# Attention and expert layer on one core: the negated row maximum moved from a matmul into free lines of the key and query tiles, and another order of the first microseconds

### Which function is being tuned?

```python
h = x + _positional_encoding(s, d, x.dtype)[None, :, :]
q = (h @ Wq + bq).reshape(b, s, H, DH)
k = (h @ Wk + bk).reshape(b, s, H, DH)
v = (h @ Wv + bv).reshape(b, s, H, DH)
scores = jnp.einsum('bshd,bthd->bhst', q, k) / np.sqrt(DH)
attn = jax.nn.softmax(scores, axis=-1)
out = jnp.einsum('bhst,bthd->bshd', attn, v).reshape(b, s, d)
out = out @ Wo + bo
y = h + out
...
x = x + _layernorm(_L0_attn_ref(_layernorm(x, axis=-1), ...), axis=-1)
x = x + _layernorm(_L0_ffn_ref(_layernorm(x, axis=-1), ...), axis=-1)
```

### What does the change do?

The 64 rows over which one head's scores are contracted are 8 lanes of 8 lines; the products use lines 0 to 5 of each lane, and lines 6 and 7 were zero. The change uses line 6 of the first three lanes for the three parts of the negated maximum, so that the first matmul adds it. On the key side these lines are set to ones once, by eight DMAs at the start. On the query side line 6 of all lanes is set to zero by one DMA per batch (from `flat`, 64 KB), and when the batch's maxima are known, two small DMAs (`lines_of_max`, 12 KB each) write the parts from `nmT`. The second matmul, `picker` and its set-up go. A batch's maxima are taken two slots earlier; PE turns them at slot 3, together with the turn of `o_norm`, and ACT copies both there. On POOL the split of the maxima comes ahead of three other groups, and the last part of `qk_part` ahead of `x1`, `h` and `h_bo`; DVE's second norm is applied at place 9 instead of 7. At the start, constants and the zeros of `vst` come first on POOL, the zeros of half of `qks` go to DVE, the product for the value bias moves behind the first turn of `h` and into `ps_av`, and 10 warming matmuls ahead of step 0 become two in each slot of steps -2 and -1.

```diff
-WARM_STEP, WARM = 0, 10
+WARM_STEPS, WARM = (-2, -1), 2
...
-MISC = (("hT", (3,)), ("QK", (3,)), ("OT", (-1,)), ("onT", (-1,)), ("Wo", (-1,)), ("nmT", (1,)), ("xnT", (-3,)), ("VL", (3, -3)))
+MISC = (("hT", (3,)), ("QK", (3,)), ("OT", (-1,)), ("on", (1, -1)), ("Wo", (-1,)), ("xnT", (-3,)), ("VL", (3, -3)))
...
+                    def lines_of_max(q, c):
+                        bm, cm = batch(q, c, 1)
+                        if live(bm, cm):
+                            sp.wait_ge(nmT_done, nth(bm, cm, 1, 1))
+                            settled(sp)
+                            for f in range(2):
+                                lines = slice(HALF * f + NPROD, HALF * f + NPROD + 3 * DH, DH)
+                                sp.dma_start(qks[lines, cm, :, 0], nmT[HALF * f:HALF * f + 3 * HH, cm % 2]).then_inc(nm_spread[cm], 16)
...
-                            if isinstance(q, int) and 4 * q + c in (-3, -1):
-                                sp.wait_ge(zero_done, 2 if 4 * q + c == -3 else 3)
+                            if on(q, c, -3):
+                                sp.wait_ge(zero_done, NB4)
+                                sp.wait_ge(flat_done, 2)
+                                for f in range(2):
+                                    lines = slice(HALF * f + NPROD, HALF * f + NPROD + 3 * DH, DH)
+                                    for n in range(NB4):
+                                        sp.dma_start(qks[lines, n, :, 1], flat[0:3 * HH, 1]).then_inc(ones_in, 16)
+                            sp.dma_start(qks[NPROD::DH, cc, :, 0], flat[:, 0]).then_inc(spread[cc], 16)
                             newest = -1
                             for n, (qpart, kpart) in enumerate(zip(QPART, KPART)):
                                 if max(qpart, kpart) > newest:
                                     newest = max(qpart, kpart)
+                                    if newest == 1:
+                                        lines_of_max(q, c)
...
-                    def zeros():
-
-                        pool.memset(vst[:], 0.0).then_inc(v_done, 1)
-                        pool.memset(qks[:, 2:].bitcast(F32), 0.0).then_inc(zero_done, 1)
...
+                    pool.memset(vst[:], 0.0).then_inc(v_done, 1)
...
+                        if live(bm, cm):
+                            if has_prior(bm, cm, 2):
+                                pb, pc = batch(bm, cm, -2)
+                                act.wait_ge(nm_spread[pc], add(32 * pb, 32))
+                            nc.scalar.copy(nmT[:, cm % 2], misc[:, S:S + S // 2].bitcast(BF16)).then_inc(nmT_done, 1)
...
-                        b, cc = batch(q, c, 1 if u < 4 else 2)
+                        b, cc = batch(q, c, 1 if u < 2 else 2)
...
                             if u == 0:
-                                pe.wait_ge(misc_free, add(misc_use(*batch(q, c, -1), "nmT"), 1))
+                                if on(q, c, 0):
+                                    pe.wait_ge(ones_in, 32 * NB4)
+                                pe.wait_ge(nm_spread[c], add(32 * q, 32))
...
-                                    nc.tensor.matmul(ps_st[u % 2][:, g], ks[rows, c, i, kt * P:(kt + 1) * P],
-                                                     qs[rows, c, i, :], start=True, stop=False)
-                                for g in (n, 2 + n):
-                                    f, i = hs[g]
-                                    rows = slice(HALF * f, HALF * (f + 1))
-                                    last = nc.tensor.matmul(ps_st[u % 2][:, g], picker[rows, i], nmT[rows, c % 2],
-                                                            start=False, stop=True)
+                                    last = nc.tensor.matmul(ps_st[u % 2][:, g], ks[rows, c, i, kt * P:(kt + 1) * P],
+                                                            qs[rows, c, i, :], start=True, stop=True)
...
-                            uu = (u + 4) % 8
+                            uu = (u + 6) % 8
                             t, pair = uu // 4, uu % 4 * 2
                             if uu == 0:
-                                pe.wait_ge(spread[cc], add(16 * NPROD * b, 16 * NPROD))
+                                pe.wait_ge(spread[cc], add(16 * (NPROD + 1) * b, 16 * (NPROD + 1)))
```

More of the change, by code:

```diff
@@ L231, in build @@
             nmT = sa("nmT", [P, 2, S], BF16)
-            pick_sum = sa("pick_sum", [P, HH])
-            picker = sa("picker", [P, HH, P], BF16)
+            flat = sa("flat", [P, 2, S], BF16)
             o_aug = sa("o_aug", [P, 2, S])
@@ L295, in build @@
             bvo_done, bvo_ps = sem("bvo_done"), sem("bvo_ps")
-            v_done, turned, logit_done, picker_done = sem("v_done"), sem("turned"), sem("logit_done"), sem("picker_done")
+            v_done, turned, logit_done = sem("v_done"), sem("turned"), sem("logit_done")
+            nm_spread = [sem(f"nm_spread{n}") for n in range(NB4)]
+            nmT_done, flat_done, ones_in = sem("nmT_done"), sem("flat_done"), sem("ones_in")
             nm0_done, nmr_done, nm1_done, nm2_done = (sem(f"nm{n}_done") for n in range(4))
@@ L345, in run @@
                         b, cc = batch(q, c, 3)
+                        if not live(b, cc):
+                            lines_of_max(q, c)
                         if live(b, cc):
@@ L382, in _ @@
                                            pattern=[[-1, P]], channel_multiplier=1).then_inc(consts, 1)
-                    def zeros():
-                        pool.memset(vst[:], 0.0).then_inc(v_done, 1)
-                        pool.memset(qks[:, 2:].bitcast(F32), 0.0).then_inc(zero_done, 1)
[L388 to L392, removed]
+                    pool.memset(nm_part[:], 0.0).then_inc(consts, 1)
+                    pool.iota(iota[:], pattern=[[1, S]], base=0, channel_multiplier=0,
+                              allow_small_or_imprecise_dtypes=True).then_inc(consts, 1)
+                    pool.iota(batch_row[:], pattern=[[S, B], [0, M]], base=0, channel_multiplier=0,
+                              allow_small_or_imprecise_dtypes=True).then_inc(consts, 1)
+                    pool.memset(vst[:], 0.0).then_inc(v_done, 1)
                     def rsqrt(n, b, c):
@@ L420, in run @@
                         b4, c4 = batch(q, c, 4)
+                        if live(br, cr):
+                            rsqrt(3, br, cr)
                         if live(b2, c2):
@@ L429, in run @@
                                 pool.tensor_tensor(out=z2b[:, t], in0=z2g[:, t], in1=bet_sb[:], op=ALU.add).then_inc(bet_done, 1)
-                        if live(br, cr):
-                            rsqrt(3, br, cr)
-                        if live(b4, c4):
-                            rsqrt(0, b4, c4)
-                        if live(b3, c3):
-                            pool.wait_ge(part0_done, nth(b3, c3, 1, 1))
-                            pool.tensor_tensor(out=qk_rest[:], in0=qk[:], in1=qk_part[:, c3 % 2, 0::5], op=ALU.subtract
-                                               ).then_inc(rest_done, 1)
-                        if live(b2, c2):
-                            rsqrt(2, b2, c2)
                         if live(bm, cm):
@@ L447, in run @@
                             if has_prior(bm, cm, 1):
-                                pool.wait_ge(misc_full, add(misc_use(*batch(q, c, -1), "nmT"), 1))
+                                pool.wait_ge(misc_full, add(misc_use(*batch(q, c, -1), "on"), 1))
                             settled(pool)
@@ L457, in run @@
                             pool.tensor_tensor(out=parts[2], in0=rest, in1=parts[1], op=ALU.subtract).then_inc(nm2_done, 1)
+                        if live(b4, c4):
+                            rsqrt(0, b4, c4)
+                        if live(b3, c3):
+                            pool.wait_ge(part0_done, nth(b3, c3, 1, 1))
+                            pool.tensor_tensor(out=qk_rest[:], in0=qk[:], in1=qk_part[:, c3 % 2, 0::5], op=ALU.subtract
+                                               ).then_inc(rest_done, 1)
+                        if live(b2, c2):
+                            rsqrt(2, b2, c2)
+                        if live(b3, c3):
+                            pool.wait_ge(part1_done, nth(b3, c3, 1, 1))
+                            pool.tensor_tensor(out=qk_part[:, c3 % 2, 4:0:-3], in0=qk_rest[:], in1=qk_part[:, c3 % 2, 2:4], op=ALU.subtract
+                                               ).then_inc(part2_done, 1)
                         if live(b2, c2):
@@ L475, in run @@
                                                ).then_inc(h_done, 1)
-                        if on(q, c, -4):
-                            zeros()
                         if on(q, c, -3):
@@ L484, in run @@
                             pool.wait_ge(bvos_done, ST)
[L485 to L489, removed]
                         if live(b3, c3):
@@ L562, in run @@
                                 pb, pc = batch(b3, c3, -2)
-                                act.wait_ge(spread[pc], add(16 * NPROD * pb, 16 * NPROD))
```

(59 more changed lines are left out.)

### What does the profiler show before the change?

How to read it: one execution, slowest core, us unless ns; L and a number is a source line. 1 busy time by engine, 2 the same in 40 slices (tenths; PEclk the granted TensorE clock), 3 DMA queues, 4 the chain that set the end, 5 groups by cost and what they waited for, 6 DMA issues and landing times. The chain is left out here.

```text
span 985.5 us, 26124 instructions
## 1 busy us (share of the span) xinstructions
PE 876.8 (89%) x9246; PEld 575.2 (58%) x9246; DVE 701.1 (71%) x1501; ACT 587.9 (60%) x1068; POOL 613.6 (62%) x1137
## 2 busy tenths in 40 slices
PE   1489999999999999999999625999998999999892
PEld 1245555555555555555554314778887787788782
DVE  5458998889888998988888733765646474647344
ACT  1347888888888888888887423433353445334423
POOL 5434777777777777777764447465357737863527
PEclk9999999999999999999999856999999999999996
DMA  1323423323232332334341102111012102111102
GB/s 40 82 74 109 117 72 100 80 81 87 73 105 66 95 80 80 95 92 130 104 123 56 49 22 53 50 33 33 12 55 68 42 21 80 52 33 50 49 1 65
DMA packets 96530, 66.72 MB, mean 68 GB/s; under 512 B 9280, under 2 KB 92352, under 8 KB 96448
## 3 DMA queue, kind: packets, MB, share of 16 engines
q1 hardware_dynamic: 84528, 50.62, 18.9%
q0 software_dynamic: 4096, 8.40, 3.2%
q10 hardware_dynamic: 7824, 6.63, 2.3%
HBM read 27.86 MB, written 12.58 MB: 41 GB/s over the span
## 5 line engine op out<-in xcount | busy, mean ns | idle before, releaser
L690 DVE TENSOR_REDUCE nm<-ps_s 128x4 f32<-128x1024 f32 x256 | 312.3, 1220 | 60.2 <-PE ps_s L814 57.1
L524 ACT ACTIVATE probs<-ps_st 128x1024 f32<-128x1024 f32 x256 | 261.8, 1023 | 24.8 <-PE ps_st L801 22.9
L829 PE MATMUL ps_av<-probs,vst 128*32 128x256 f32 x2048 | 164.2, 392 | 0.9 <-ACT o_aug L546 0.6
L796 PE MATMUL ps_st<-qks 64*128 64x256 bf16 x1024 | 129.0, 276 | 0.0
L801 PE MATMUL ps_st<-nmT,picker 64*128 64x256 bf16 x1024 | 126.3, 270 | 0.0
L1355 PE MATMUL ps_d<-wd_sb,hid 128*64 128x128 f32 x1408 | 115.3, 273 | 0.9 <-DVE hid L1285 0.9
L814 PE MATMUL ps_s<-qks 64*128 64x256 bf16 x1024 | 102.0, 278 | 15.4 <-DVE nm L690 13.8
L1355 PEld LDWEIGHTS ps_d<-wd_sb,hid 128*64 128x64 f32 x1408 | 111.4, 137 | 4.8 <-issue 3.2
L1186 ACT ACTIVATE silu<-ps_g 128x512 f32<-128x512 f32 x128 | 76.3, 596 | 60.2 <-PE ps_g L1344 58.0
L1285 DVE TENSOR_TENSOR hid<-silu,ps_u 128x512 f32<-128x512 f32 x88 | 60.2, 685 | 68.4 <-PE ps_u L1344 34.8
L406 POOL TENSOR_TENSOR rstd<-veps,neghalf 128x2 f32<-128x2 f32 x128 | 91.0, 711 | 5.3
(11 more groups left out here) (171 smaller groups left out, 1862.2 us busy)
## 6 DMA issues: line engine op xcount, KB each, us to landing
qks<-qk_part SPq DMA_DIRECT2D x192, 128.0 KB, 2.4
x_in<-x SPq DMA_DIRECT2D x32, 128.0 KB, 2.1
x_res<-x SPq DMA_DIRECT2D x32, 128.0 KB, 2.3
x_scratch<-x SPq DMA_DIRECT2D x32, 128.0 KB, 1.9
xn_scratch<-xn SPq DMA_DIRECT2D x32, 128.0 KB, 1.8
wu_sb<-x_scratch SPq DMA_DIRECT2D x32, 128.0 KB, 2.2
out<-wu_sb SPq DMA_DIRECT2D x32, 128.0 KB, 1.9
wg_sb<-wg ACTq DMA_DIRECT2D x8, 256.0 KB, 3.1
```

The costliest lines, as they stand in the source:

```text
L524: nc.scalar.activation(probs[:, u % 4], ps_st[u % 2][:], ACT.Exp, scale=SCALE).then_inc(exp_done, 1)
L690: dve.tensor_reduce(out=heads2[:, :, pair:pair + 2], in_=ps_s[:], axis=AX.X, op=ALU.max, negate=True).then_inc(max_done, 1)
L796: nc.tensor.matmul(ps_st[u % 2][:, g], ks[rows, c, i, kt * P:(kt + 1) * P], qs[rows, c, i, :], start=True, stop=False)
L829: last = nc.tensor.matmul(ps_av[32 * g:32 * g + 32, f], vst[:, c, kt, HH * f + i], probs[:, u % 4, g], start=(s2 == 0 and kt == 0), stop=( ...
```

### What were the times without the change?

| | |
|---|---|
| time, median of 3 runs (lowest to highest) | 987.15 us (986.69 to 988.11) |
| time of the profiled execution, and its span | 987.37 us, 985.5 us |
| PE busy | 876.8 us (89%), 9246 matmuls |
| DVE busy | 701.1 us (71%) |
| ACT busy | 587.9 us (60%) |
| POOL busy | 613.6 us (62%) |
| DVE row maxima, `nm` from `ps_s` | 256 of 1220 ns, 312.3 us |
| ACT exponentials, `probs` from `ps_st` | 256 of 1023 ns, 261.8 us |
| PE `ps_st` from `qks` / from `nmT` and `picker` | 129.0 us / 126.3 us, 1024 each |
| DMA issues `qks` from `qk_part` | 192, 128 KB each, 2.4 us to landing |

### What happened to the run time?

Change in run time: -0.31%.

The kernel takes 984.09 us (median of 8 runs, 982.29 to 985.67) against 986.92 us before in the same runs: ratio 0.9969, with a 95% interval of 0.9958 to 0.998. It is faster by 2.8 us, where 31 were forecast.

A forecast was written before the change was run, and what follows sets the result against it. PE was taken to bound the steady attention stage, with DVE next. A gain of 0.8 us a step over some 30 steps (25 us) plus 6 us in the opening gave 987 - 31 = 956 us, between 938 and 975.

The forecast's parts named there:

- DVE's 14.0 us becomes the next bound: Steady attention step: with 1.75 us of PE's time gone, DVE's 14.0 us of work bounds, still waiting for scores in most slots.
- A step of about 14.75 us, a gain of 0.8 us: Steady attention step: from 15.57 us to about 14.75 us, worth 25 us over some 30 full steps.
- That work is on the path: Transposed scores in the steady step: dropping half their matmuls takes 16 x 0.11 = 1.75 us of PE's time off the path.
- I count 6 us net: Opening: bias column's copy and 4.21 us of warming leave the path, against eight transfers of ones and the first maxima's DMA.
- The strongest way to the other side: SP's transfer queue: parts or lines 1 us late every step give 16.5 us steps, about 1010 us; slower overall had chance 0.09.
- six transfers take 5.75 us to issue: SP's queue in a steady step: a batch's six transfers take 5.75 us to issue, and three more join them.

### Why was the prediction wrong?

The forecast was 956 us, the measured time 984.09 us. The main cause is a wait that the forecast didn't hold: the change let DVE's second norm and a long POOL instruction start together. With nothing changed but POOL's order, so that this instruction (the last part of the queries and keys) comes after `h` again, the kernel took 963.06 us, 21 us less. That run is called the one without the wait below.

- "DVE's 14.0 us becomes the next bound": this is the step that failed. The sum put the step at 14.0 us of DVE's work, taken from the kernel before, and 0.75 us of waits. Measured were 45.65 / 50 x 16.07 = 14.67 us of DVE's busy time, with the norm's wait in it, and 1.40 us of idle time. The norm moved from place 7 to 9 in DVE's order while POOL's 1.16 us instruction moved ahead of the residual, to just behind the root that the norm waits for. One of the norm's two instructions then waits until POOL is done: the pair took 1.39 us in the traced slot, and 0.76 us a step more in the mean (735 against 353 ns for one). The step grew from 15.62 to 16.07 us. When the norm was moved to place 11 instead, with POOL's order as changed, it was back at 336 ns and the kernel took 969.16 us. So either half of the pair, moved away, makes the norm short again and shortens the step.
- The Trainium skill, page "SBUF — State Buffer", section "Who interferes with whom", says that DVE and GpSimd share a pair of ports, that a `tensor_scalar` of DVE can take it in a two-port mode, and that whoever starts second then blocks fully. The traces agree: DVE's `tensor_scalar`, 0.10 us behind POOL, ended 0.33 us after POOL's end, which is the time of one of its two instructions; in the kernel as changed with its score matmuls doubled it started 0.31 us behind POOL, and again ended 0.33 us after POOL's end. POOL's instruction stayed at 1157 ns. The other order, with POOL starting second, was not tried. The section also says that a `tensor_reduce` doesn't contend on trn2; the row maxima took 1220 ns before and 1217 after.
- "A step of about 14.75 us, a gain of 0.8 us": this term was too large by itself. Without the wait the step was 15.25 us, a gain of 0.37. DVE was then busy 45.91 us in 50 from 300 to 350 us, which is the forecast's 14.0 us of a step, but it idled 1.25 us and not 0.75: PE and DVE bind in different slots. In the slot with the gate's and the values' products DVE's maxima of that run start 2.21 us apart (410.01 to 412.22 us) and DVE waits for PE; in the slot of the second norm they start 1.99 us apart and PE waits for DVE. A saving of 0.22 us in each slot counts only where PE binds. So it was in part luck that this run, at 963.06 us, lies near the forecast of 956: it gained 13.8 us up to the first exponential, where 6 were forecast, and 13.2 us from there to the last one, where 25 were.
- "That work is on the path": in part. Issuing each of the remaining score matmuls twice, which puts as much work back on PE, cost 14.1 us without the wait (0.45 us a step of 1.75) and about 6.6 us in the kernel as changed. From the kernel before to the kernel as changed PE went from 49.95 to 44.45 us busy in 50, and most of what it saved became waiting for DVE's maxima: over 200 to 520 us the waits for them rose from 6.6 to 44.0 us for PE's weight loads and from 0.6 to 24.4 us for its matmuls before the scores.
- "I count 6 us net" for the opening: the mechanism was right, the size too small. The first exponential starts 11.7 us earlier. The first turn of `h` alone came 8.4 us earlier (18.82 to 10.45 us), and in the last slots ahead of step 0 four of the `ps_s` matmuls took 0.39 us where they took 0.61 before; the forecast had no term for that, and no run here isolates what made them shorter. The earlier start carries the small plus of the result; from the first to the last exponential the kernel lost 6.7 us.
- The strongest way to the other side was put at SP's queue, with "six transfers take 5.75 us to issue". Those 5.75 us are not all issuing: in the kernel after, six are issued in 3.90 us in the opening, and 0.56 + 3.23 us in a steady step. With POOL's order put back the last five were issued at the same point of the step, in the same 3.23 us, and the kernel was 21 us faster, so the queue is not what held it.
- What would have told it: the forecast quoted the copy of the bias column, 6.96 us on DVE for 128x128 numbers, ending between 0.3 and 0.4 us after two POOL fills of 3.51 us (10.23 to 17.20 us). It was read as time that leaves the path, not as the sign that a DVE copy may wait for POOL. With POOL idle the same copy took 0.19 us. POOL's two fills beside that copy, in the kernel before:

```profile
10.23 3.51 POOL L386 MEMSET vst<- 128x4096 f32 x1
...
13.69 3.51 POOL L387 MEMSET qks<- 128x4096 f32 x1
```

### What carries over to other kernels?

When a change moves instructions on DVE and on POOL, lay the two new orders side by side at the new times: a DVE instruction that reads and writes SBUF, like the norm and the copy of the bias column here, may have to wait for all the rest of a long POOL instruction behind which it starts, and a wait for a common signal starts the two together in every step. A group whose mean grows while its shape stays (353 to 735 ns here) is the first line to look for. When work is taken from the busiest engine of a pipeline of uneven slots, count the saving slot by slot: here 1.75 us of work were worth 0.45.

### What was not expected of the hardware?

The wait fell on DVE alone: POOL's subtraction took 1159 ns before and 1157 after, while one norm instruction went from 346 to as much as 1145 ns. The price was also not fixed by the order of the instructions alone, but by the moment at which they met: with the score matmuls issued twice and the orders of DVE and POOL unchanged, the norm started 0.31 us behind POOL in the traced slot and not 0.10, and its two instructions took 1.18 us and not 1.39. Over all steps the norm's median fell from 690 to 596 ns, and the wait cost 13.8 us and not 21.
